# A loop over pipeline passes on five engines, written out as 35 passes with constant waits

### What does this kernel compute?

```python
h_mod = jnp.einsum('bnme,ed->bnmd', concat(h_i, h_j), W_pre) + b_pre
deg = adj.sum(-1)
mean = einsum('bnm,bnmd->bnd', adj, h_mod) / max(deg, 1)
var = relu(einsum('bnm,bnmd->bnd', adj, h_mod * h_mod) / max(deg, 1) - mean * mean)
mx = max over neighbours of h_mod;  mn = min over neighbours of h_mod
m = concatenate([mean, mx, mn, sqrt(var + EPS)])
amp = m * (log(deg + 1) / AVG_D_LOG);  att = m * (AVG_D_LOG / log(deg + 1))
y = einsum('bne,ed->bnd', concatenate([x, m, amp, att]), W_post) + b_post
out = layernorm(x + y)
```

### What was edited?

All engines lose their loop. The four compute engines go through 35 written-out passes, and SyncE through 32 written-out loads and stores; every wait has a constant, every slice a constant offset. Each engine does the same operations in the same order.

```diff
@@
-LOOP_FIRST, UNROLL = 8, 4
-LOOP_TRIPS = (B - LOOP_FIRST) // UNROLL
@@
         def steps(eng, one_step):
-            def has(s):
-                return "".join(n for i, n in enumerate("PQMZ") if 0 <= s - i < B)
-            for s in range(LOOP_FIRST):
-                one_step(s, s % 4, has(s))
-            with eng.Fori(0, LOOP_TRIPS) as i:
-                for u in range(UNROLL):
-                    one_step(UNROLL * i + (LOOP_FIRST + u), u, "PQMZ")
-            for s in range(B, B + 3):
-                one_step(s, s % 4, has(s))
+            for s in range(B + 3):
+                one_step(s, s % 4, "".join(n for i, n in enumerate("PQMZ") if 0 <= s - i < B))
@@
             load_chunk(1)
-            for b in range(2, 2 * UNROLL):
-                load_chunk(b)
+            for b in range(2, B):
+                if b < CHUNKS:
+                    load_chunk(b)
                 load(b, b % 4)
                 if b >= STORE_LAG:
                     store(b - STORE_LAG, (b - STORE_LAG) % 4)
-            with sp.Fori(0, B // UNROLL - 2) as i:
-                for u in range(UNROLL):
-                    load(UNROLL * i + (2 * UNROLL + u), u)
-                    store(UNROLL * i + (2 * UNROLL + u - STORE_LAG), (u - STORE_LAG) % 4)
```

### What did one profiled run look like?

One profiled execution on the slowest core, in us unless ns is written; L12 is line 12 of the kernel. 1 busy time (PEld: TensorE's weight loads), 2 busy tenths in 40 slices (PEclk: granted clock), 3 DMA queues, 4 the chain that ended last, 5 costly groups with the idle time before them and its releaser, 6 DMA issues.

```text
span 693.4 us, 16069 instructions
## 1 busy us (share of the span) xinstructions
PE 598.7 (86%) x4419; PEld 418.9 (60%) x4419; DVE 598.3 (86%) x713; ACT 561.5 (81%) x1194; POOL 402.3 (58%) x561
## 2 busy tenths in 40 slices
PE   4789899879999789997999979999899979999874
PEld 3457566656666566664666656666566656666643
DVE  2798799987999779997999959999699977999994
ACT  4788898887999688887888858988688977888850
POOL 3487688566555556654456654555655544666521
PEclk9698899998999999999999989999999998999995
DMA  7532110000000000000000000000000000000000
GB/s 227 166 140 81 54 54 17 9 24 25 25 24 25 17 8 23 23 23 17 15 16 23 23 24 23 16 18 13 24 23 23 23 17 8 23 4 4 4 5 8
DMA packets 20104, 22.80 MB, mean 33 GB/s; under 512 B 3412, under 2 KB 11732, under 8 KB 20052
## 3 DMA queue, kind: packets, MB, share of 16 engines
q1 hardware_dynamic: 20052, 22.26, 10.6%
HBM read 20.15 MB, written 2.10 MB: 32 GB/s over the span
## 4 chain that ended last, share of the span: by engine, by line
PE 44%; ACT 22%; issue 18%; DVE 10%; ACTq 1%; DVEq 0%; POOL 0%; POOLq 0%
PE ps_main L407 12%; PE ps_a L376 9%; ACT hot L503 9%; PE ps_hot L363 7%; DVE acc L650 7%; ACT tableT L509 3%; ACT parts L537 3%; PE ps_b L432 3%; PE ps_b L428 3%; PE ps_b L429 3%; PE ps_a L357 2%; ACT uv L517 2%; PE ps_b L350 2%; PE ps_b L388 2%; ACT y_sq L555 1%
## 5 line engine op out<-in xcount | busy, mean ns | idle before, releaser
L650 DVE TENSOR_TENSOR acc<-ps_main,acc 128x1024 f32<-128x1024 f32 x384 | 468.4, 1220 | 68.8 <-PE ps_main L407 42.4
L503 ACT ACTIVATE hot<-ps_hot,hot_bias 128x512 fp32r<-128x512 f32 x416 | 285.5, 700 | 9.3 <-PE ps_hot L363 8.9
L407 PE MATMUL ps_main<-hot,tableT 64*128 64x256 f32 x1664 | 215.9, 339 | 24.5 <-DVE acc L650 23.1
L407 PEld LDWEIGHTS ps_main<-hot,tableT 64*128 64x128 f32 x1664 | 128.7, 191 | 111.7 <-issue 54.2
L509 ACT ACTIVATE tableT<-ps_a 128x512 fp32r<-128x512 f32 (+1 forms) x224 | 127.1, 567 | 63.9 <-PE ps_a L376 59.5
L363 PE MATMUL ps_hot<-mask,sign 128*128 128x256 bf16 x832 | 169.9, 288 | 6.7 <-ACT hot L503 4.5
L824 POOL TENSOR_TENSOR result<-y_out,rstd 128x128 f32<-128x128 f32 x32 | 25.3, 790 | 209.7 <-DVE rstd L667 209.7
L806 POOL TENSOR_TENSOR parts<-table,parts 128x832 fp32r<-128x832 f32 x64 | 128.2, 2016 | 32.1 <-ACT parts L537 32.0
L376 PE MATMUL ps_a<-ident_r,parts 128*128 128x128 f32 x832 | 115.5, 261 | 28.8 <-ACT tableT L509 23.1
L376 PEld LDWEIGHTS ps_a<-ident_r,parts 128*128 128x128 f32 x832 | 85.0, 142 | 77.3 <-ACT tableT L509 42.1
L640 DVE TENSOR_TENSOR table<-table,ps_b 128x52 f32<-128x52 f32 (+2 forms) x192 | 82.5, 431 | 15.5 <-PE ps_b L350 15.2
(11 more groups left out here) (85 smaller groups left out, 621.6 us busy)
## 6 DMA issues: line engine op xcount, KB each, us to landing
adj_in<-in_adj_dram SPq DMA_DIRECT2D x32, 256.0 KB, 2.6
adj_all<-in_adj_dram SPq DMA_DIRECT2D x8, 1024.0 KB, 5.3
x_in<-in_x_dram SPq DMA_DIRECT2D x32, 64.0 KB, 1.8
out_dram<-result SPq DMA_DIRECT2D x32, 64.0 KB, 1.6
sign_f<-in_sign_dram SPq DMA_DIRECT2D x1, 832.0 KB, 4.7
w_ms<-in_L_gnn_W_post_dram SPq DMA_DIRECT2D x2, 48.0 KB
w_mx<-in_L_gnn_W_post_dram SPq DMA_DIRECT2D x2, 48.0 KB
w_fold<-in_L_gnn_W_post_dram SPq DMA_DIRECT2D x2, 48.0 KB
```

Source lines behind the costliest of these rows:

```text
L407: last = pe.matmul(ps_main[(c + f) % 2][:, j, r % 2, :], tableT[c % 2][rows, r, :], hot[c % 2][rows, r, :], start=True, stop=True)
L503: nc.scalar.activation(hot[c % 2][:, 2 * f:2 * f + 2, :], ps_hot[(c + f) % 2][:], ACT.Relu, bias=hot_bias[:, 0:1]).then_inc(s_hot, 1)
L650: nc.vector.tensor_tensor(a, ps_main[(c + r) % 2][:], a, ALU.max).then_inc(s_acc, 1)
```

### What were the times without the change?

| | before |
|---|---|
| measured time, median of 3 runs (lowest to highest) | 698.23 us (694.19 to 700.7) |
| profiled execution, its own time | 695.66 us |
| its span | 693.4 us |
| instructions executed | 16069 |
| busy: TensorE matmul, VectorE, ScalarE, GpSimd | 598.7 (86%), 598.3 (86%), 561.5 (81%), 402.3 us (58%) |
| mean granted TensorE clock, as a share of full speed | 0.946 |
| instruction queues q14 and q8 | 38 and 14 packets, 0.31 and 0.23 MB |
| ScalarE idle before L543, put down to "issue" | 17.9 us, 6 times |

### What was predicted before the run?

The passes set the pace, with TensorE, VectorE and ScalarE all near full. Removing five jumps saves 27.3 us; with a possible microsecond at loop entry and some hidden starts, 27 us off 698.2 gives 671 us (663 to 681, 8 chances in 10).

### Faster or slower?

New time over old: 0.9666, so faster.

| | before | after |
|---|---|---|
| measured time, median (lowest to highest), 4 runs of each | 697.78 us (694.19 to 700.7) | 673.65 us (673.44 to 676.39) |
| ratio after / before, 95% interval | | 0.9666 (0.9614 to 0.9718) |
| profiled execution, its own time | 695.66 us | 676.39 us |
| its span | 693.4 us | 674.6 us |

The account below looks back on a forecast made before the run.

Parts of the forecast that it names:

- TensorE pauses too: At each trip start: ScalarE idles 3.5 us, VectorE waits for its copy (16.1 us over the span), TensorE also pauses.
- The five jumps' worth: Passes 8 to 31: removing five jumps back saves 27.3 us, 487.42 less 24 passes of 19.17.
- The term that was taken for nothing: Written-out passes against repeated ones: one written-out pass took 19.38 us, called close to 19.17; nothing was added for it.
- The microsecond for the entry to the loop: At the entry into the loop, before pass 8: the change may give back another microsecond.
- The way to slower: Fresh code slows all 24 passes by 2.35 us, adding 56 us: about 727 us; slower by over 1% had chance 0.04.
- single pieces of work on degrees and logarithms: In the two passes before the loop: such work, not fresh code, explains their 20.95 and 22.08 us.

### Why was the prediction right, and where a term was off?

The prediction was 671 us (663 to 681); 673.65 us was measured. Direction and size came from the right place; one term was taken for nothing and another, the end, was not looked at.

**The main cause: ScalarE stopped at each jump back of its loop.** Before, ScalarE stood idle 3.3 to 3.9 us at each of five jumps, waiting for nothing that the profile shows, and VectorE waited for the copy that came late; the span held five such stops and now holds none, and the 24 passes that held them took 466.29 us in place of 487.42. The cause is shown by runs that change which engine jumps, and how often. With ScalarE written out and the four other engines still in their loop, the kernel took 670.19 us against 696.45; with ScalarE in the loop and the other compute engines written out, it took 704.37 us. With loops of two trips in place of six, one jump and not five, it took 676.81 us. In front of the change the stop looked like one of the whole pipeline, and the prediction read it so ("TensorE pauses too"); it is ScalarE's, and the others wait: TensorE's pause of 3.1 to 3.7 us ends with a copy of ScalarE's.

**What the stop is.** It needs a long way back. Five jumps over an empty body at the same places of ScalarE's code left the time at 669.5 us, no worse than the 670.19 us without them. In the trace ScalarE goes through 311 instructions from one jump to the next, VectorE 227, GpSimd 167 and TensorE 1350, each weight load and matmul counted. The last three needed 0.26 to 0.35 us from the branch to the next instruction, ScalarE 2.4 to 2.6 us. With bodies three times as many passes long (919, 675, 494 and 4030 instructions) all four needed 3.3 to 3.9 us, and at that one jump TensorE stood idle for 3.5 us and VectorE for 2.0 us on their own account.

What ScalarE waits for is code. Behind each of its five jumps queue q14, which brings code, carried a packet of 8 KB, 0.9 us after the branch, and ScalarE's next instruction came 1.5 to 1.7 us after that packet's start; a second packet followed, and the copy came 1.5 to 2.0 us after its start. The five jumps of the kernel with ScalarE alone in the loop show the same. In sum q14 carried 38 packets in the kernel before and 20 when ScalarE alone was written out, though the code it goes through is longer then; with ScalarE's loop beside written-out code of the others it carried 48, with all written out 30. The Trainium skill, "Runtime: NRT & Kernel Launch", section "Instruction fetch mechanics", has it as a rule: a taken branch whose target is not in the window that the engine holds has to fetch it before it goes on. The trace agrees: packets of code and stops of 3.3 to 5.0 us at ScalarE's long jumps, neither at the short ones. The Trainium skill's "Advanced Engine Details and Errata", section "Control Flow Timing", gives about 108 ns for a compare-and-branch. The short jumps are near it, with 0.17 us to the next instruction when taken and 0.08 us when not; at ScalarE's long ones it was 2.4 to 2.6 us, so the figure is not the price of a loop. At which length of body a stop begins was not tried.

**The five jumps' worth was sized right.** The step was: 487.42 us for 24 passes, less 24 passes of 19.17 us, gives 27.3 us. The stop itself is only 3.3 to 3.9 us of the 5.3 us that a jump cost on average. The rest lies in the next pass, 20.3 or 21.7 us long, in which TensorE's granted clock, after it had stood idle for 3.1 to 3.7 us, was 0.92 or 0.84 of full speed on average; four of its look-up matmuls took 0.80 us in the slow part and 0.50 us at full clock. By summing whole passes and not stops, the prediction had this in: 26.6 us at the jumps. With ScalarE alone written out the kernel gained 26.3 us.

**The term that was taken for nothing: a pass with constant waits on TensorE takes 19.38 us and not 19.17.** The prediction asked whether written-out passes run as fast as repeated ones, found one of 19.38 us, and called it close to 19.17. It was no scatter: all 23 passes behind pass 8 took 19.38 us in the kernel after. That gives back 23 x 0.21 = 4.8 us. With TensorE in the loop and all other compute engines written out, passes took 19.17 us and the kernel 670.55 us. It is not the bringing of new code: in the kernel with loops of two trips, TensorE went through some 4000 new instructions in its first trip, at 19.16 us a pass, with waits from registers. What is left is the form of the waits, or the instructions that work them out and stand between the others; no run parts the two. With constant waits TensorE's weight loads stand idle, over four passes, 2.0 us longer before the transposes and sums and 1.2 us shorter before the look-ups; why was not found.

**The microsecond for the entry to the loop was not there.** Pass 8, the first of the old loop, took 20.06 us in it and 20.47 us written out. The 27.3 us already held the 0.9 us by which that pass was longer than others, so to give back another microsecond would have counted it twice.

**The end was left out.** In the profiled execution the last stretch, from ScalarE's last accumulator copy on, took 30.4 us after and 27.6 us before; the operations are the same. The granted clock fell to half speed 2.3 us into it, against 11.3 us before: its mean was 0.54 and 0.71. The four other kernels whose time fell have ends of 29.9 to 30.5 us too, and the one with ScalarE alone in the loop 27.9 us; what sets the moment at which the clock falls was not found. With it the account of the two spans closes: 21.1 us less in the 24 passes, 0.5 less ahead of them and 2.8 more behind, together the 18.8 us between 693.4 and 674.6.

**How near the number came is in part luck.** The two executions with a trace differ by 19.3 us (695.66 and 676.39), the medians by 24.1 us: the one before is quicker than its median, the one after the slowest of its four. So the traces show some 6 us of the forecast 27 lost in the passes and 2.8 us at the end; where the other executions won part of it back has no trace.

**The way to slower did not come.** It was that fresh code makes the two long passes before the loop, 20.95 and 22.08 us. They are as long after, 20.96 and 21.73 us, and the steady passes behind them are not. The prediction put them down to single pieces of work on degrees and logarithms, which no run tried; in the second of them the granted clock was 0.87 before and 0.88 after, so part of its length may be the clock.

### What carries over to other kernels?

Look at what ends the idle time at the head of each trip: an engine that comes late there for no reason that the profile shows may be paying for its jump back, and packets of code behind its branch bear it out. One such engine stops a pipeline that is tied together by semaphores. Fix that engine alone: here ScalarE written out gave 670.19 us (ratio 0.9583) and all engines written out 673.65 us (ratio 0.9666), each against the same kernel before. Written-out passes that a kernel already has are a sample of what the change makes of the others; a difference of 1% between two steady passes is to be taken at its word and multiplied by their number.

### What did the runs show of the hardware?

- A jump back over a body of 311 instructions stopped ScalarE 3.3 to 4.3 us, over one of 919 it was 5.0 us; five jumps back over an empty body showed no stop. Each of the five jumps before had packets of code of 8 KB behind it and 2.4 to 2.6 us from the branch to the next instruction, a short jump 0.17 us.
- VectorE, GpSimd and TensorE had the next instruction 0.26 to 0.35 us behind their jumps over 227, 167 and 1350 instructions, and 3.3 to 3.9 us over 675, 494 and 4030.
- TensorE's granted clock fell to half speed after its pause of 3.1 to 3.7 us at ScalarE's stop, and the pass behind took 20.3 or 21.7 us in place of 19.17.
- The same TensorE work with constant waits took 19.38 us a pass, and 19.17 us with waits worked out in registers, though it then has more instructions to go through.
